# Masked adds of three attention loops moved from VectorE to GpSimd (in the one-head layer, three of five) in a four-layer GNN kernel

### What does this kernel compute?

```python
def gat_layer(x, W, a_src, a_dst, bias, src, dst, heads, out_c, concat):
    h = (x @ W).reshape(n, heads, out_c)
    al_s = jnp.einsum('nhc,hc->nh', h, a_src)
    al_d = jnp.einsum('nhc,hc->nh', h, a_dst)
    e = jax.nn.leaky_relu(al_s[src] + al_d[dst], 0.2)
    m = jax.ops.segment_max(e, dst, num_segments=n)
    ex = jnp.exp(e - m[dst])
    z = jax.ops.segment_sum(ex, dst, num_segments=n)
    alpha = ex / (z[dst] + 1e-16)
    out = jax.ops.segment_sum(h[src] * alpha[:, :, None], dst, num_segments=n)
    ...
# third attention layer: the same form, 12 heads of 64, with relu(agg + res) at the end
```

### Which lines change?

The add of `CT` to a tile, L1305 of the kernel before, moves to a new loop in GpSimd's program, which waits for each tile's `l_ok` and signals a new semaphore `q_ok`; ScalarE's exponential waits for that instead of `d_ok`. In the loops with 8 and 12 heads all five tiles of a head go there. In the one-head layer tiles 1 and 3 stay on VectorE and tiles 0, 2 and 4 go to GpSimd. The operands, buffers, tile sizes and everything else stay.

```diff
--- before.py
+++ after.py
@@ -214,9 +214,10 @@
         g_in = [sem(f"g_in{b}") for b in range(GB)]
 
 
-        A = [{m: sem(f"{m}_{n}") for m in ("al_ok row_tp row_cp row_st rs0 rd0 rm0 mx mx_ok z_ok l_ok d_ok p_ok o_mm o_ev"
+        A = [{m: sem(f"{m}_{n}") for m in ("al_ok row_tp row_cp row_st rs0 rd0 rm0 mx mx_ok q_ok z_ok l_ok d_ok p_ok o_mm o_ev"
                                            + (" rs1 rd1 rm1 o_r" if n != 1 else "")).split()} for n in range(3)]
 
+        ADD_DVE = ((), (1, 3), ())
         FT_BANK = (0, 4, 6)
         HEADS = ((H2, C2), (1, D), (H3, C3))
 
@@ -558,6 +559,27 @@
                 pool.sem_inc(S["pool_nop"], 1)
             gathers(2)
 
+            def q_tiles(n):
+
+                H, s = HEADS[n][0], A[n]
+
+                def one(it, j, t):
+                    if t in ADD_DVE[n]:
+                        return
+                    pool.wait_ge(s["l_ok"], 5 * (2 * it + j) + t + 11)
+                    pool.tensor_tensor(zt[:, t, :], zt[:, t, :], CT[:, t, :], ALU.add).then_inc(s["q_ok"], 1)
+                if H == 1:
+                    for t in range(NG):
+                        one(0, 0, t)
+                else:
+                    with pool.Fori(0, H // 2) as it:
+                        for j in range(2):
+                            for t in range(NG):
+                                one(it, j, t)
+            pool.wait_ge(S["ct_ln"], 1)
+            for n in range(3):
+                q_tiles(n)
+
 
         @block.scalar
         def _(act):
@@ -753,7 +775,13 @@
 
                 def e(it, i):
 
-                    act.wait_ge(s["d_ok"], 10 * it + i + 1)
+                    j, t = i // NG, i % NG
+                    by_dve = [u for u in range(NG) if u in ADD_DVE[n]]
+                    by_pool = [u for u in range(NG) if u not in ADD_DVE[n]]
+                    if t in ADD_DVE[n]:
+                        act.wait_ge(s["d_ok"], len(by_dve) * (2 * it + j) + by_dve.index(t) + 1)
+                    else:
+                        act.wait_ge(s["q_ok"], len(by_pool) * (2 * it + j) + by_pool.index(t) + 1)
                     if H > 1:
                         act.wait_ge(s["o_mm"], 10 * it + i + 1)
                     act.activation(out_tile(i % 2, i % NG), zt[:, i % NG, :], ACT.Exp).then_inc(s["p_ok"], 1)
@@ -1296,13 +1324,10 @@
                 dve.sem_inc(S["dve_nop"], 1)
                 dve.scalar_tensor_tensor(zt[:, t, :], rowM[:, j, :], al[:, 2, t, ds(2 * it + j, 1)], zt[:, t, :],
                                          ALU.add, ALU.max).then_inc(s["l_ok"], 1)
-
-            def masked(n, it, i):
-
-                s = A[n]
-                t = i % NG
-                dve.wait_ge(s["l_ok"], 10 * it + i + 11)
-                dve.tensor_tensor(zt[:, t, :], zt[:, t, :], CT[:, t, :], ALU.add).then_inc(s["d_ok"], 1)
+                if t - 1 in ADD_DVE[n]:
+                    dve.wait_ge(s["l_ok"], k + 10)
+                    u = zt[:, t - 1, :]
+                    dve.tensor_tensor(u, u, CT[:, t - 1, :], ALU.add).then_inc(s["d_ok"], 1)
 
             def head_out(n, it, j, put, steps):
 
@@ -1325,15 +1350,12 @@
                 def pair(it, first, last):
                     for i in range(2 * NG):
                         leaky(n, it, i)
-                        if i:
-                            masked(n, it, i - 1)
                         if i % NG < 3 and not last:
                             maximum(n, it + 1, i // NG, ((0, 1), (2, 3), (4,))[i % NG])
                         if i == 3 and not first:
                             head_out(n, it - 1, 1, put, steps)
                         if i == NG + 3:
                             head_out(n, it, 0, put, steps)
-                    masked(n, it, 2 * NG - 1)
                 for j in range(2):
                     maximum(n, 0, j, range(NG))
                 pair(0, True, False)
@@ -1384,9 +1406,6 @@
             maximum(1, 0, 0, range(NG))
             for t in range(NG):
                 leaky(1, 0, t)
-                if t:
-                    masked(1, 0, t - 1)
-            masked(1, 0, NG - 1)
             dve.wait_ge(v_in[1], 80)
             link(dve.tensor_tensor(x[:], x[:], vec[:, 1, :].unsqueeze(1).to_broadcast([P, NG, D]), ALU.add))
             dve.sem_inc(S["vec_ok"], 1)
```

### What does the profiler show before the change?

The page is one execution under the profiler, slowest core; times in us unless marked ns, Lnnn a source line. Parts: engine busy times, 40 slices in busy tenths (PEclk is TensorE's granted clock), DMA queues, the critical chain, the costliest instruction groups (busy, mean ns, idle before and its releaser), DMA issues.

```text
span 2541.6 us, 36225 instructions
## 1 busy us (share of the span) xinstructions
PE 2026.8 (80%) x10546; PEld 1784.7 (70%) x10547; DVE 1407.0 (55%) x2365; ACT 930.7 (37%) x1151; POOL 634.5 (25%) x628
## 2 busy tenths in 40 slices
PE   3999787679997696669999999966669847657875
PEld 3999785458887684468999998964447737636775
DVE  5841226754442366755555555435772679546995
ACT  1222225532221135524455444534541246213553
POOL 0001766710007727702222222105740000000000
PEclk9999898889998798879999999977889867875555
DMA  3556556724454237735777778756741021111211
GB/s 105 158 179 187 140 156 210 240 91 143 144 156 146 65 127 235 237 114 189 260 249 258 261 245 258 258 189 219 235 135 32 1 80 55 48 34 42 63 62 51
DMA packets 206659, 384.95 MB, mean 151 GB/s; under 512 B 19347, under 2 KB 174373, under 8 KB 206590
## 3 DMA queue, kind: packets, MB, share of 16 engines
q1 hardware_dynamic: 173934, 253.16, 30.4%
q0 software_dynamic: 31216, 128.89, 17.3%
q10 hardware_dynamic: 1440, 1.97, 0.2%
HBM read 295.56 MB, written 88.39 MB: 151 GB/s over the span
## 4 chain that ended last, share of the span: by engine, by line
PE 54%; DVE 16%; issue 12%; DMA 9%; ACT 4%; POOL 2%; another core or an unknown queue 1%; DVEq 1%; POOLq 0%; ACTq 0%; SPq 0%
PE ps L1583 40%; DMA arena<-U,ixb 4%; PE ps L1491 3%; DMA arena<-in_L_gnn_W_rel 2%; DVE arena L1274 2%; POOL arena L480 2%; DVE arena L1297 2%; ACT hT_hi L682 2%; DVE arena L1305 2%; DVE hT_lo L973 1%; PE ps L1596 1%; PE ps L1783 1%; PE ps L1709 1%; PE ps L1477 1%
## 5 line engine op out<-in xcount | busy, mean ns | idle before, releaser
L1583 PE MATMUL ps<-w_hi,hT_hi 128*128 128x384 f32 x2172 | 772.4, 356 | 68.8 <-DVE hT_lo L1020 24.4
L1583 PE MATMUL ps<-w_hi,hT_lo 128*128 128x384 f32 x2172 | 744.0, 343 | 1.5 <-issue 1.4
L1583 PE MATMUL ps<-w_lo,hT_hi 128*128 128x384 f32 x2172 | 744.2, 343 | 0.4 <-issue 0.4
L1583 PEld LDWEIGHTS ps<-w_hi,hT_hi 128*128 128x128 f32 x2172 | 422.9, 195 | 84.1 <-issue 57.6
L1583 PEld LDWEIGHTS ps<-w_lo,hT_hi 128*128 128x128 f32 x2172 | 422.6, 195 | 4.7 <-issue 4.4
L1583 PEld LDWEIGHTS ps<-w_hi,hT_lo 128*128 128x128 f32 x2172 | 421.2, 194 | 2.3 <-issue 2.3
L480 POOL DMA_INDIRECT arena<-U,ixb x252 | 298.6, 1185 | 102.2 <-issue 67.4
L973 DVE SCALAR_TENSOR_TENSOR hT_lo<-arena,wgt,hT_hi 128x768 fp32r<-128x768 f32 x252 | 256.7, 1019 | 115.7 <-ACT hT_hi L682 93.8
L682 ACT ACTIVATE hT_hi<-arena,wgt 128x768 fp32r<-128x768 f32 x252 | 235.0, 936 | 187.0 <-DMA arena<-U,ixb 149.3
L1491 PE MATMUL ps<-hT_hi,onehot 128*128 128x512 f32 x504 | 183.0, 451 | 138.9 <-DVE hT_lo L973 101.4
L577 ACT ACTIVATE arena<-ps 128x384 f32<-128x384 f32 x160 | 78.1, 491 | 539.9 <-PE ps L1583 430.8
(11 more groups left out here) (230 smaller groups left out, 2416.6 us busy)
## 6 DMA issues: line engine op xcount, KB each, us to landing
arena<-in_L_gnn_W_rel SPq DMA_DIRECT2D x74, 1152.0 KB, 5.8
U<-arena SPq DMA_DIRECT2D x292, 192.0 KB
arena<-in_L_gnn_W SPq DMA_DIRECT2D x36, 1152.0 KB
U<-z SPq DMA_DIRECT2D x28, 864.0 KB
arena<-terms_d SPq DMA_DIRECT2D x42, 320.0 KB, 3.9
arena<-rows_d SPq DMA_DIRECT2D x21, 320.0 KB, 3.7
arena<-in_L_gnn_root SPq DMA_DIRECT2D x4, 1152.0 KB
arena<-U,ixb POOLq DMA_INDIRECT x252
```

The lines of the kernel that those rows point to most:

```text
L1583: ins = pe.matmul(acc, l, r[:, j, kt, :], start=(n == 0), stop=(n == 3 * KT - 1))
```

### How long did it take before?

| | before |
|---|---|
| median of three runs | 2543.39 us |
| profiled execution, its own time | 2543.39 us |
| its span | 2541.6 us |
| PE busy | 2026.8 us (80%) |
| VectorE (DVE) busy | 1407.0 us (55%) |
| ScalarE (ACT) busy | 930.7 us (37%) |
| GpSimd (POOL) busy | 634.5 us (25%) |
| mean granted TensorE clock | 0.853 of full |

### Faster or slower?

New time over old: 1.0141, so slower.

The changed kernel took 2582.22 us (median of four runs, 2574.44 to 2590.82) against 2543.61 us before (four runs, 2537.33 to 2547.73): 38.6 us more by these medians. The ratio, 1.0141 with a 95% interval of 1.0104 to 1.0178, is taken over all 22 fast executions of the changed kernel (a 23rd, of 2602.48 us, was slow and is left out) and is worth about 36 us. The forecast was 2586 us, with a range of 2510 to 2630. The profiled execution after has a span of 2573.7 us, 32.1 us above that of before.

The account below looks back on a forecast made before the run. VectorE bounds the attention loops; with GpSimd's adds serial to it, a head goes from 14.9 to 17 us, 20 x 2.1 = 42 us, plus 1 or 2 in the one-head layer: 2543 + 43 = 2586 us, range 2510 to 2630.

Parts of the forecast that it names:

- The bound: Loops with 8 and 12 heads: VectorE is the bound, with no gap of note between 2380 and 2500 us.
- The exclusion, and that it works both ways: Attention loops: a GpSimd instruction reading SBUF and a VectorE one with two SBUF inputs wait for each other; VectorE's side assumed.
- The price of the add on GpSimd: Masked add of 640 columns on GpSimd: 1.2 to 1.6 us, 7 us a head, estimated from a memset's time.
- The sum: 20 heads at 17 us, 42 us lost, and 1 or 2 us in the one-head layer: 2586 us.
- two terms: Each head of both loops: five adds of 0.82 us, 4.1 us, leave VectorE; GpSimd's adds take 7 us.
- less 0.8 that would hide: Serial head: 16.5 us if all of VectorE's other work hides, 18 if none does; 17 taken.
- The strongest other side: Loops with 8 and 12 heads: adds run free on GpSimd, head about 12.3 us, 52 us gained, 2491 us; faster 0.2.

### Why was the prediction right?

**The main cause of the measured outcome: the adds that moved to GpSimd read SBUF, and most of VectorE's time beside them goes to instructions with two SBUF inputs; the two exclude each other, so moving the work didn't make it parallel, it made it longer.** Each add that left took 0.74 us off VectorE and cost it 1.11 us in waiting, five times a head, and the attention layers took 38.7 us more. With a GpSimd add of the same size put beside the kernel before, whose result nobody used, the time rose by 104 us to 2655.49 (one execution); with GpSimd memsets in its place, which kept GpSimd busier (75.8 against 59.1 us of the same 120) and read nothing, it didn't move (ratio 0.9989, 0.9958 to 1.0020).

**The bound.** The forecast took VectorE as the engine that sets the pace of both attention loops. It did before and after: in five heads of the twelve-head loop, cut from output to output, VectorE was busy 69.4 of 75.1 us before and 79.2 of 85.0 after, 92 and 93%. For the last heads of the twelve-head loop it did not: there VectorE has no maxima left to compute, and the chain that ended last in the kernel before runs through two groups of 50 matmuls of 10.6 us each. The groups of those five heads, before:

```profile
L1297 DVE SCALAR_TENSOR_TENSOR arena<-arena,al 128x640 f32<-128x640 f32 x25 | 22.0, 882 | 2.3 <-DVE x L1420 1.7
L1305 DVE TENSOR_TENSOR arena<-arena,counts 128x640 f32<-128x640 f32 x25 | 20.3, 818 | 0.0
L1274 DVE CUSTOM_DVE_ANT_0 arena<-arena,counts 128x640 f32<-128x640 f32 x25 | 19.7, 819 | 0.0
L1418 DVE TENSOR_TENSOR kinv<-kinv,h 128x320 f32<-128x320 f32 x5 | 2.5, 492 | 0.7
...
L1278 DVE TENSOR_TENSOR mz<-mxt,al 128x5 f32<-128x5 f32 x5 | 0.8, 168 | 0.7 <-DVE mxt L1274 0.5
```

and after:

```profile
L1302 DVE CUSTOM_DVE_ANT_0 arena<-arena,counts 128x640 f32<-128x640 f32 x25 | 37.0, 1507 | 0.0
L1325 DVE SCALAR_TENSOR_TENSOR arena<-arena,al 128x640 f32<-128x640 f32 x25 | 24.4, 988 | 2.4 <-DVE x L1439 1.7
L1306 DVE TENSOR_TENSOR mz<-mxt,al 128x5 f32<-128x5 f32 x5 | 6.3, 1264 | 0.7 <-DVE mxt L1302 0.5
L1437 DVE TENSOR_TENSOR kinv<-kinv,h 128x320 f32<-128x320 f32 x5 | 5.0, 999 | 0.7
```

The masked adds of 20.3 us are gone. In their place the maxima grew by 17.3 us, the small add behind them by 5.5, the leaky ReLU by 2.4 and the residual add by 2.5: 27.7 us, or 1.11 us for each of 25 adds. An add that was removed had freed only 0.74 us and not its 0.82, since in the kernel before the next large instruction starts that long after it: 18.5 us for 25. The difference is +9.2 us for five heads; measured were 85.0 - 75.05 = 9.95, and 0.7 us are not accounted for.

**The exclusion, and that it works both ways.** The forecast read from the trace before that a two-column GpSimd copy lasted until the end of the 2.56 us VectorE instruction that had begun before it, and assumed that VectorE waits likewise. The reading rested on one copy, but the whole trace bears it out:

```profile
L539 POOL COPY lixb<-lidx x34: 182/183/2410, 1112.4 to 1628.1; 128x2 int32 x34
```

The three numbers are the shortest, the median and the longest duration in ns. Of these 34 copies 15 started while a two-input VectorE instruction of 2.56 us ran, and all 15 ended 0.03 to 0.05 us after it; the other 19 took 0.18 us. The assumption of the other direction held too: an unblocked GpSimd add takes 1.53 us, and the VectorE instruction behind it takes up to 2.16 instead of 0.82. It goes with the second SBUF input of the maximum: with a plain one-input maximum in its place the changed kernel took 2540.10 us, 42 less than 2582.22, and its attention part 473.7 us, 49 less, while the same replacement in the kernel before changed nothing (ratio 0.9995, 0.9965 to 1.0025). The Trainium skill, SBUF — State Buffer, "Who interferes with whom", states that a VectorE instruction with two SBUF inputs contends with a GpSimd instruction that reads SBUF and not with one that only writes it, and that `tensor_reduce` never does on this chip; the runs agree in each: 2.15 us held, 0.63 us memsets beside rows of 0.82 us, and reductions of 0.801 to 0.820 us.

**The price of the add on GpSimd.** It was put at 1.2 to 1.6 us from a memset's time, by the count of operands. The memset of 640 columns, put at 0.6 us, measured 0.63, and the add 1.53 us where it met nothing, 2.06 where it waited for VectorE first. The Trainium skill, GPSIMD Engine Reference, "Elementwise — side-by-side cycle accounting", gives 4497 ns for a `tensor_tensor` add of 2048 f32 columns; scaled to 640 this is an estimate of 1.4 us, 8% below the trace.

**The sum.** The forecast had 17 us for a head instead of 14.9, twenty times, and 1 or 2 us for the one-head layer: 43 us in all. Measured in the twelve-head loop: 15.0 to 17.0 us. That the head came out so close is in part luck, since two terms were off and offset each other. The forecast took 4.1 us a head off VectorE and added 7 us of adds, less 0.8 that would hide, so 6.2; the trace has 5 x 0.74 = 3.7 us off and 5 x 1.11 = 5.6 on, because an add falls in part on instructions that it doesn't hold. In the eight-head loop a head took 13.6 us before and 15.4 after, so less was lost than assumed. And the heads are not alike: up to the first output each loop lost 4.5 us, while for the last three outputs the eight-head loop lost 3.7 us and the twelve-head loop only 0.4. Of those 3.7 us, 2.5 are two long vector instructions beside the last adds (1920 columns, 2.15 to 3.48 and 1.36 to 2.57 us). Together the loops lost 15.7 and 21.0 us, 36.7 where the forecast had 42. The one-head layer lost 0.9. The last 1.1 us lie between the loop and that layer, where no GpSimd add runs; this stretch took 78.5 to 79.7 us in the six profiled executions, so they are not put down to the change.

**The strongest other side.** It was a head of 12.3 us and 2491 us, if the adds ran free. They didn't, but half of that case showed itself: with the maximum's second input gone a head took 13.7 us and the kernel 2540.10 us, against 2551.03 us for the kernel before with the same maximum. That the slow add lies in the chain of a tile isn't what cost the time, since in that run the chain is the same and the kernel is faster than before.

### What carries over to other kernels?

Before an elementwise operation with SBUF inputs goes from VectorE to GpSimd, count which VectorE instructions will run beside it. In this kernel those with two SBUF inputs were held until the GpSimd add ended, and the add until the one in progress ended; then the move pays only if the part of GpSimd's time that falls on such instructions (1.11 us an add here) is below what VectorE is relieved of (0.74 us). The trace of the kernel before can show this ahead of the change: a short GpSimd copy whose longest duration is many times its median (2.41 against 0.18 us here), and which ends with a VectorE instruction, is the sign.

### What did the runs show of the hardware that was not expected?

- The two engines took turns. Although VectorE mostly had a next instruction ready, none of the 103 GpSimd adds waited beyond the VectorE instruction in progress: typically 2.06 us against 1.53 free, and 3.44 us for the one that started with 2.05 us of a 1920-column instruction left. So GpSimd wasn't starved, and VectorE paid.
- A short VectorE instruction is held for about as long as a long one: an add of five columns, 0.17 us, was held to 1.26 us.
- A VectorE product with one input in PSUM and one in SBUF, of 0.49 us, ran inside a GpSimd add unhindered.
- A VectorE `tensor_scalar` of 1920 f32 columns, one SBUF input, was held too: 2.57 us for one of the first two in the changed kernel, 1.36 for the other and for both before. That is not the two-input rule. The trace with GpSimd memsets beside the loop shows more, since there it met a GpSimd instruction that only writes:

```profile
2186.10 1.70 DVE L1382 TENSOR_SCALAR R<-h 128x1920 f32<-128x1920 f32 x1
2186.74 1.23 POOL L572 MEMSET oh_s<- 128x640 f32 x1 [0.15 <-POOL oh_s L572]
...
2187.84 1.36 DVE L1384 TENSOR_SCALAR h<-h 128x1920 f32<-128x1920 f32 x1
2188.12 1.24 POOL L572 MEMSET oh_s<- 128x640 f32 x1 [0.15 <-POOL oh_s L572]
```

  The `tensor_scalar` took 1.70 us instead of 1.36, and these two memsets 1.23 and 1.24 us where the other 298 took 0.63. So beside such an instruction a memset is not free. The Trainium skill, SBUF — State Buffer, "Who interferes with whom", names `tensor_scalar` among the operations that can use the shared ports in a 2-port mode, which contends with GpSimd; the two memsets fit that, and no run here varied it.
